# Expert tiles ordered by graph, and the last stage run inside the expert loop

**Profiler page.** One profiled execution on the slowest core, in us unless ns is written; L12 is line 12 of the kernel. 1 busy time (PEld: TensorE's weight loads), 2 busy tenths in 40 slices (PEclk: granted clock), 3 DMA queues, 4 the chain that ended last, 5 costly groups with the idle time before them and its releaser, 6 DMA issues.

```text
span 653.6 us, 12100 instructions
## 1 busy us (share of the span) xinstructions
PE 474.6 (73%) x2981; PEld 379.8 (58%) x2981; DVE 362.4 (55%) x1505; ACT 327.1 (50%) x934; POOL 366.4 (56%) x387
## 2 busy tenths in 40 slices
PE   4799999999999989632067777678766786746660
PEld 3477777776776767531066676678665785732220
DVE  3357888888888867563114333334333352333995
ACT  3687777777777776310034444344444453321443
POOL 3002477776677755577215555565555555652886
PEclk9999999999999999855568898897888888876996
DMA  6048333434333331112355545455554554506962
GB/s 201 16 161 277 98 115 113 114 114 119 114 114 113 99 102 34 34 37 81 103 131 163 145 136 162 139 160 145 168 148 126 156 151 146 153 8 209 287 188 88
DMA packets 89156, 84.45 MB, mean 129 GB/s; under 512 B 11192, under 2 KB 75616, under 8 KB 88960
## 3 DMA queue, kind: packets, MB, share of 16 engines
q1 hardware_dynamic: 78656, 65.95, 35.3%
q0 software_dynamic: 8704, 16.93, 7.5%
q10 hardware_dynamic: 1728, 0.80, 0.4%
HBM read 61.39 MB, written 23.28 MB: 130 GB/s over the span
## 4 chain that ended last, share of the span: by engine, by line
PE 38%; DVE 26%; another core or an unknown queue 12%; issue 9%; ACT 6%; POOL 4%; DMA 2%; SPq 1%; DVEq 1%; ACTq 1%; POOLq 0%
PE bank L848 10%; PE bank L841 8%; PE bank L718 3%; POOL final_rstd L502 3%; PE bank L726 3%; DVE bn L888 3%; DVE prob L904 2%; PE bank L748 2%; PE bank L835 2%; PE bank L708 2%; DVE final_var L1170 2%; DVE no_edge L882 2%; DVE y L1136 2%; DVE x_sb L933 2%
## 5 line engine op out<-in xcount | busy, mean ns | idle before, releaser
L494 POOL DMA_INDIRECT expert_results<-y,xg x144 | 142.5, 989 | 130.1 <-DVE y L1138 91.7
L453 POOL DMA_INDIRECT expert_bins<-row_out,slots x128 | 137.1, 1071 | 42.3 <-issue 33.3
L661 ACT ACTIVATE hidT<-bank,b_cols 128x128 f32<-128x128 f32 x288 | 92.1, 377 | 133.2 <-PE bank L841 65.0
L1136 DVE TENSOR_TENSOR y<-bank,b_all 128x128 f32<-128x128 f32 x144 | 41.4, 287 | 163.5 <-PE bank L848 81.1
L848 PE MATMUL bank<-w_sb,hidT 128*128 x576 | 106.0, 313 | 29.3 <-ACT hidT L661 25.0
L848 PEld LDWEIGHTS bank<-w_sb,hidT 128*128 128x128 f32 x576 | 88.5, 220 | 38.1 <-issue 38.1
L841 PE MATMUL bank<-xgT,w_cur 128*128 128x128 f32 x576 | 100.2, 302 | 6.8 <-issue 6.8
L841 PEld LDWEIGHTS bank<-xgT,w_cur 128*128 128x128 f32 x576 | 88.2, 219 | 7.9 <-issue 7.9
L726 PEld LDWEIGHTS bank<-vh,probT 128*128 128x128 f32 x512 | 65.8, 196 | 28.2 <-issue 13.9
L726 PE MATMUL bank<-vh,probT 128*128 128x128 f32 x512 | 70.9, 283 | 11.1 <-DVE probT L912 8.7
L835 PE MATMUL bank<-ident,xg 128*128 128x128 f32 x144 | 44.3, 308 | 39.6 <-DVE y L1136 26.4
(11 more groups left out here) (138 smaller groups left out, 785.0 us busy)
## 6 DMA issues: line engine op xcount, KB each, us to landing
w_cur<-in_L_ffn_w_dram SPq DMA_DIRECT2D x144, 128.0 KB
adj_sb<-in_adj_dram SPq DMA_DIRECT2D x16, 1024.0 KB
xg<-expert_bins SPq DMA_DIRECT2D x144, 65.0 KB
yy<-expert_results SPq DMA_DIRECT2D x16, 512.0 KB, 4.1
x_sb<-in_x_dram SPq DMA_DIRECT2D x16, 256.0 KB
out_dram<-x_sb SPq DMA_DIRECT2D x16, 256.0 KB, 2.2
expert_results<-y,xg POOLq DMA_INDIRECT x144
expert_bins<-row_out,slots POOLq DMA_INDIRECT x128
```

The source lines that it names most:

```text
L453: nc.gpsimd.indirect_dma_start(bins, bass.IndirectOffsetOnAxis(ap=slots[:, r, i, j:j + 1], axis=0), row_out[:, r, j, i, :], None).then_inc ...
L494: nc.gpsimd.indirect_dma_start(results, bass.IndirectOffsetOnAxis(ap=xg[:, t % XS, D:D + 1].bitcast(U32), axis=0), y[:, t % XS, :], None, ...
L661: r = nc.scalar.activation(hidT[:, t % NB, c * P:(c + 1) * P], hidden_of(t, c), ACT.Relu, bias=b1_cols[:, bass.ds(e * FC + c, 1)])
L1136: V.tensor_tensor(y[:, v, :], out_psum(t), b2_all[:, bass.ds(e * D, D)], ALU.add).then_inc(s_biased, 1)
```

**Starting point.**

| what | value |
| --- | --- |
| time, median of 3 runs | 653.31 us (653.11 to 654.05) |
| the profiled execution: its time, its span | 655.38 us, 653.6 us |
| PE busy over the span | 474.6 us (73%) |
| vector engine busy | 362.4 us (55%) |
| ScalarE busy | 327.1 us (50%) |
| GpSimd busy | 366.4 us (56%) |
| GpSimd instructions in 330 to 345 us, 345 to 360 us | 4, 10 |
| transfers' share in 450 to 480 us, in 620 to 630 us | 0.53, 0.89 |
| granted TensorE clock in 450 to 480 us, in 620 to 630 us | 0.92, 1.00 |

**Reference program.**

```python
x = x + gnn(layernorm(x), adj)          # per graph: masked softmax attention, two products, elu
u = layernorm(x)
topk_vals, topk_idx = top_k(u @ gate_w + gate_b, 2)
topk_w = softmax(topk_vals)
h = relu(einsum('bsh,ehf->bsef', u, w1) + b1)            # 16 experts, 128 -> 256
expert_out = einsum('bsef,efh->bseh', h, w2) + b2        # 256 -> 128
moe = sum(topk_w[..., None] * take(expert_out, topk_idx))
y = u + moe
out = x + (y - mean(y)) / sqrt(var(y) + eps) * gamma + beta
```

**Modification.** The table now makes one segment for each pair of graph and expert, in the order of the graphs: a tile belongs to the graph in which its first row lies. A graph is complete once its own segments and those tiles that began in earlier graphs are through, so graph g can be reloaded once tile 8 g + 22 and all before it are scattered. Graphs are numbered backwards in `expert_results`, and each scatter names only the part of it that isn't complete. From step 33 on, one graph of the last stage runs with every eight tiles, spread over the tiles by fixed offsets on each engine. The product with gamma moves from GpSimd to the vector engine, joined with the subtraction of the mean; the last product and sum are one instruction per 128 tokens there, and ScalarE does none of the last stage. Two banks of PSUM go to the last stage, six stay for the tiles, with products two steps apart in place of three. The tiles number 143, beta is added ahead of the loop, and the first eight loads of w1 are issued by ScalarE ahead of its part of the loop (before: the first twelve, by the queue of SyncE). The bias is added in place in PSUM.

```diff
@@ -36,16 +36,16 @@
     TU = 16
     XS = 16
     WS = 12
-    NB = 8
+    NB = 6
+    WF = 8
     XT = TOK * K // P + E
+    NT = XT - 1
     XC = 2
-    XB = 8
+    SEG = G * E
     XP = XT // XC
     assert XT % TU == 0
     TURNS = XT // TU
-    assert 2 * (TURNS - 1) == G
-    YB = 4
-    OB = 4
+    YB = 6
     VB = 4
     RB = 4
 
...
@@ -226,7 +229,7 @@
         res_v = results.rearrange("(g i p k) d -> g p i (k d)", g=G, p=P, k=K)
 
         def load_results(eng, g):
-            eng.dma_start(yy[:, g % YB, :, :], res_v[g]).then_inc(s_yy[g % YB], 16)
+            eng.dma_start(yy[:, g % YB, :, :], res_v[G - 1 - g]).then_inc(s_yy[g % YB], 16)
 
         def tile_at(array, k, i):
             t = k * TPG + i
@@ -292,7 +295,18 @@
                 if t % TU == TU // 2:
                     self.fetch(t // TU + 1)
 
-        LAG = 3
+        LAG = 2
+
+        LOAD_AT, SUM_AT, STATS_AT, CENTRE_AT, RSTD_AT, FINAL_AT, STORE_AT = 38, 41, 38, 39, 33, 42, 52
+
+        def graph_at(t, first):
+
+            return (t - first) // 8 if t >= first and (t - first) % 8 == 0 and (t - first) // 8 < G else None
+
+        def not_finished(t):
+
+            done = (t - E - 7) // 8 + 1 if t >= E + 7 else 0
+            return (G - done) * TPG * P * K
 
         def xT_of(t):
 
@@ -305,6 +319,10 @@
         def out_psum(t):
 
             return bank[t % NB][:, 3 * P:3 * P + D]
+
+        def sums_of(g):
+
+            return bank[NB + g % 2][:, :]
 
         def free_registers(eng, regs):
             for r in regs:
@@ -317,6 +335,9 @@
 
             if g >= 0:
                 eng.wait_ge(s_bin[g % RB], 16 * K * TPG * (g // RB + 1))
+
+        def load_expert(eng, e, t):
+            eng.dma_start(w1_cur[:, t % WS, :], w1[bass.ds(e, 1)].rearrange("a p f -> p (a f)")).then_inc(s_w1[t % WS], 16)
 
         block = ctx.enter_context(nc.Block())
 
...
@@ -371,41 +392,48 @@
             experts = TileNumbers(sp, expert_i, E - 1)
 
             def load_w1(t):
-                e = experts.of(t)
                 wait_for(sp, s_mm1, t - WS + 1)
-                sp.dma_start(w1_cur[:, t % WS, :], w1[bass.ds(e, 1)].rearrange("a p f -> p (a f)")).then_inc(s_w1[t % WS], 16)
-
-            for t in range(WS):
-                load_w1(t)
+                load_expert(sp, experts.of(t), t)
+
             starts.fetch(0)
+            experts.fetch(0)
+            out_v = out.rearrange("g (i p) d -> g p i d", p=P)
+
+            def store(g):
+                sp.wait_ge(s_fo, g + 1)
+                sp.dma_start(out_v[g], xg_of(g)).then_inc(s_out, 16)
+
+            def load_sums(g):
+                wait_for(sp, s_sum, g - YB + 1)
+                load_results(sp, g)
+
             sp.wait_ge(s_pad, 16 * E)
             for g in range(G - RB, G):
                 bin_wait(sp, g)
-            for t in range(XT):
+            for t in range(NT):
                 row = starts.of(t)
                 wait_for(sp, s_sc[t % XS], 16 * (t // XS))
                 sp.dma_start(xg[:, t % XS, :], bins[bass.ds(row, P), :]).then_inc(s_xg[t % XS], 16)
-                if t >= WS:
+                if t >= WF:
                     load_w1(t)
+                if graph_at(t, LOAD_AT) is not None:
+                    load_sums(graph_at(t, LOAD_AT))
+                if graph_at(t, STORE_AT) is not None:
+                    store(graph_at(t, STORE_AT))
                 starts.ahead(t)
                 experts.ahead(t)
 
-            for u in range(XS):
-                sp.wait_ge(s_sc[u], 16 * (XT // XS))
-            out_v = out.rearrange("g (i p) d -> g p i d", p=P)
-
-            for g in range(YB):
-                load_results(sp, g)
-            for g in range(G):
-                if g + YB < G:
-                    sp.wait_ge(s_sum, g + 1)
-                    load_results(sp, g + YB)
-                if g >= 3:
-                    sp.wait_ge(s_fo, g - 2)
-                    sp.dma_start(out_v[g - 3], xg_of(g - 3)).then_inc(s_out, 16)
-            for g in range(G - 3, G):
-                sp.wait_ge(s_fo, g + 1)
-                sp.dma_start(out_v[g], xg_of(g)).then_inc(s_out, 16)
+            loaded = (NT - 1 - LOAD_AT) // 8 + 1
+            stored = (NT - 1 - STORE_AT) // 8 + 1
+            first = NT - XS
+            for g in range(loaded, G):
+                for t in range(first, 8 * g + E + 7):
+                    sp.wait_ge(s_sc[t % XS], 16 * (t // XS + 1))
+                first = 8 * g + E + 7
+                load_sums(g)
+                store(stored + g - loaded)
+            for g in range(stored + G - loaded, G):
+                store(g)
             sp.wait_ge(s_out, 16 * G)
 
 
...
-            nc.gpsimd.iota(token2[:, :, :], [[1, K], [K * P, TILES]], base=0, channel_multiplier=K).then_inc(s_const, 1)
+            nc.gpsimd.iota(token2[:, :, :].rearrange("p k (g i) -> p k g i", g=G), [[1, K], [-K * N, G], [K * P, TPG]],
+                           base=K * N * (G - 1), channel_multiplier=K).then_inc(s_const, 1)
...
@@ -491,29 +520,20 @@
 
             def scatter_results(t):
                 pool.wait_ge(s_y, t + 1)
-                nc.gpsimd.indirect_dma_start(results, bass.IndirectOffsetOnAxis(ap=xg[:, t % XS, D:D + 1].bitcast(U32), axis=0),
-                                             y[:, t % XS, :], None, bounds_check=TOK * K - 1,
+                nc.gpsimd.indirect_dma_start(results[0:not_finished(t), :],
+                                             bass.IndirectOffsetOnAxis(ap=xg[:, t % XS, D:D + 1].bitcast(U32), axis=0),
+                                             y[:, t % XS, :], None, bounds_check=not_finished(t) - 1,
                                              oob_is_err=False).then_inc(s_sc[t % XS], 16)
-            for t in range(XT):
-                scatter_results(t)
 
             def final_power(g):
                 pool.wait_ge(s_fvar, g + 1)
                 nc.gpsimd.tensor_tensor(final_rstd[:, g % VB, :], final_var[:, g % VB, :], half[:, 0:TPG], ALU.pow).then_inc(s_frs, 1)
-
-            def gamma_product(g):
-                pool.wait_ge(s_fn, g + 1)
-                nc.gpsimd.tensor_tensor(outn[:, g % OB, :, :], outn[:, g % OB, :, :],
-                                        gamma_all[:, :].rearrange("p (a d) -> p a d", a=1).to_broadcast((P, TPG, D)),
-                                        ALU.mult).then_inc(s_fg, 1)
-            pool.wait_ge(s_late, 16 * LATE)
-            for g in range(G + 1):
-                if g < G:
-                    final_power(g)
-                if g >= 1:
-                    if g < G:
-                        pool.wait_ge(s_shift, g + 1)
-                    gamma_product(g - 1)
+            for t in range(NT):
+                scatter_results(t)
+                if graph_at(t, RSTD_AT) is not None:
+                    final_power(graph_at(t, RSTD_AT))
+            for g in range((NT - 1 - RSTD_AT) // 8 + 1, G):
+                final_power(g)
 
 
         @block.scalar
@@ -647,6 +667,8 @@
             act.wait_ge(s_late, 16 * LATE)
             act.wait_ge(s_b1_cols, 1)
             experts = TileNumbers(act, expert_i, E - 1)
+            for t in range(WF):
+                load_expert(act, experts.of(t), t)
 
             def x_copy(t):
                 act.wait_ge(s_tx, t + 1)
...
@@ -662,22 +684,12 @@
                                              bias=b1_cols[:, bass.ds(e * FC + c, 1)])
                 r.then_inc(s_hr, 1)
 
-            for step in range(XT + LAG):
+            for step in range(NT + LAG):
                 if step >= LAG:
                     hidden_relu(step - LAG)
                     experts.ahead(step - LAG)
-                if step < XT:
+                if step < NT:
                     x_copy(step)
-
-            def normalise(g):
-                act.wait_ge(s_shift, g + 1)
-                wait_for(act, s_fo, g - OB + 1)
-                for i in range(TPG):
-                    r = nc.scalar.activation(outn[:, g % OB, i, :], bank[4 + g % 4][:, i * P:(i + 1) * P], ACT.Identity,
-                                             bias=shift[:, g % VB, i:i + 1], scale=final_rstd[:, g % VB, i:i + 1])
-                r.then_inc(s_fn, 1)
-            for g in range(G):
-                normalise(g)
 
 
         @block.tensor
@@ -831,7 +843,7 @@
             def x_transpose(t):
 
                 pe.wait_ge(s_xg[t % XS], 16 * (t // XS + 1))
-                wait_for(pe, s_biased, t - NB + 1)
+                wait_for(pe, s_y, t - NB + 1)
                 nc.tensor.transpose(xT_of(t), xg[:, t % XS, 0:D], ident[:, :]).then_inc(s_tx, 1)
 
             def first(t):
@@ -849,23 +861,26 @@
                             w2_sb[:, bass.ds((e * FC + c) * D, D)], start=(c == 0), stop=(c == FC - 1))
                 m2.then_inc(s_mm2, 1)
 
-            for step in range(XT + 2 * LAG):
+            def sums(g):
+                pe.wait_ge(s_yy[g % YB], 16 * (g // YB + 1))
+                wait_for(pe, s_fo, g - 1)
+                for j in range(K):
```

(190 more changed lines are left out.)

10 lines of the change are left out of this document (5 added, 5 removed).

**Effect.** Run time went up by 2.6%.

The kernel got slower: 669.65 us (median of 9 runs, 666.76 to 672.54) against 653.01 us (10 runs), ratio 1.0262, 95% interval 1.0239 to 1.0284. The profiled execution has a span of 667.5 us.

A forecast was written before the change was run, and what follows sets the result against it. The prediction held the loop bound by no single engine. From 653.3 us it took 46 us off the end and added 23 us of charges, giving 630, or 625 with some added work hidden; range 602 to 647 us.

The forecast's parts named there:

- The end: After the last scatter's issue: 18 to 22 us stay, so about 46 us leave the end.
- Ahead of the loop: Before the first scatter: the longer table and the beta additions were charged 5 us.
- The loop: Between first and last scatter: added work fits partly into idle time, charged 20 us, less 2 us for one tile fewer.
- bound by no single engine: In the loop of about 250 us: no one engine sets its time; scatters hold GpSimd 184 us of it.
- The strongest way that I named for a slower end: In the loop: reloads, stores and shorter lag double the waits of unknown releaser, 59 us more, about 684 us; slower 0.09.
- the 20 us that I charged: In the loop: cost of the added power, sums, statistics, variance and products, partly hidden in idle time.
- the 5.5 that I estimated: On the vector engine in the loop: statistics, variance and two products add 5.5 us per eight tiles.
- my 625 us: Whole kernel: the predicted time with some of the added work hidden, range 602 to 647 us.

**Why the prediction was wrong.**

**Main cause.** In the changed kernel GpSimd comes to the power of a graph after scatter 33 + 8 g, and waits there, in order, for a variance that the vector engine makes only after tile 38 + 8 g: 117.3 us in 15 waits, all but 9.9 us of it in the loop. With the power moved behind scatter 40 + 8 g, and the final sum and the store eight tiles later, the kernel took 605.1 us, 7.4% less than before, and no such wait was left in the loop (8.7 us at the end). With the power alone put back to its place, sum and store still late, it took 668.8 us and the wait was 116.9 us. So the place of one 1.04 us instruction in one queue cost about 64 us and turned a gain of 48.6 us into a loss.

**The end: right.** I forecast that 46 us would leave the end, with 18 to 22 us left from the last scatter's start on. That stretch was 66.1 us before and 16.9 us after, so 49.2 us left.

**Ahead of the loop: wrong sign, small.** I charged 5 us for the longer table and the beta additions; the first scatter came 6.8 us earlier, at 333.0 us for 339.8. I had left out the queue of SyncE: before, twelve loads of w1 stood ahead of the first load of rows, which was issued at 330.6 us; with the first eight given to ScalarE it was issued at 323.1 us. The table was ready 1.8 us sooner too, and the beta additions ran beside the loads.

**The loop: the step that failed.** I priced the power (the inverse square root of a graph's variance, on GpSimd) at its duration, 1.5 us per eight tiles on GpSimd, some 24 us, and let it "fit partly into idle time"; for all added work I charged 20 us. From first to last scatter the loop grew by 69.9 us. The duration was harmless: the powers were busy 16.6 us in all. What I left out was where the instruction stands in an in-order queue and when its input comes. The diff showed it: the variance is made with tile 38 and the power is asked for after scatter 33. I took GpSimd's waits for y as free room (62.8 us), but a wait put ahead of scatters whose rows are ready is no use of that room. The Trainium skill says it in its page "PSUM — Partial Sum Buffer", section "Engine vs sequencer instructions": GpSimd's queue, like ScalarE's and the vector engine's, is strict first in, first out. The trace agrees: at 435.12 us a power ends a wait of 5.35 us, and eight scatters follow 0.2 to 0.3 us apart, their rows ready.

**Why that wait wasn't hidden.** The scatters that it kept back then ran in one piece: a power and eight scatters, 11.3 us, then a wait of 5.35 or 10.29 us, 38.2 us for 16 tiles against about 28 us before. ScalarE's waits for which the profile knows no releaser went from 46.4 to 95.3 us, and fell to 24.2 us with the power moved. A wait alone does harm: the kernel before with GpSimd made to wait ahead of every eighth scatter for four more tiles, with no work added, took 694.9 us, 40.8 us more. There the other engines got on slowly while scatters ran: from 400 to 610 us the vector engine made 38 tiles' results in the 125.3 us of runs of scatters, and 63 in the 84.7 us between them. And with the scatter taken from GpSimd, rows stored in order from ScalarE's queue and not at their tokens' places, the waits without a known releaser were gone and the kernel before took 591.1 us (one run), its loop 184.0 us for 246.4. I had called the loop bound by no single engine; it was GpSimd's scatters that held it up, so time taken from them was not free.

In the changed kernel the stretches between the runs are slow as well: from 396 to 644 us, 49 tiles in 130.6 us of runs and 55 in the 117.4 us between them. In the longer waits for the variance, 8.2 to 10.9 us, the granted clock of TensorE was 0.63 to 0.73, and the sums of a graph took it 2.3 to 3.6 us, for 1.9 at full clock; the variance waits for them. How much of the 69.9 us that makes, no run isolates. Late loads were not the way: a late scatter frees its row buffer late, but from 360 us on TensorE had no wait for a load of rows, neither in the changed kernel nor in the one with the wait alone.

**The strongest way that I named for a slower end was not it.** I gave 684 us by twice as many of the waits without a known releaser, from 12 MB of reloads and stores in the loop and from the shorter lag (products two steps apart, six banks). The vector engine's, from which I had worked that out, stayed near 60 us (59.0 and 61.2); ScalarE's did double, but not for these reasons: with all reloads and stores in the loop and the short lag, but the power late, the kernel took 605.1 us; the short lag and six banks alone, in the kernel before, cost 7.4 us (661.1 us).

**The size of the rest.** With the power late, first to last scatter took 254.9 us, 7.2 us over the kernel before, so the sums, statistics, products, reloads and stores did fit into the loop, better than the 20 us that I charged. (The vector engine's part was 3.7 us a graph in the changed kernel, for the 5.5 that I estimated.) Had the wait not been there, my 625 us would have been too high by 20.

**What to carry to other kernels.**

When work of another stage is put into a loop by fixed offsets, write beside each instruction of an in-order queue the tile after which its input exists and the tile after which the queue asks for it; where it asks first, price the wait and all that queues up behind it, not the instruction. An engine's idle time is room only for work whose inputs are there: the same power cost nothing visible seven scatters later. And where waits without a known releaser come with long runs of GpSimd scatters, suspect the scatters and try the loop without them before counting any engine's slack.

**What the runs showed of the hardware that was not expected.**

**Runs of scatters hold up the other engines.** In the kernel before, 24 of the 33 waits of the vector engine and ScalarE without a known releaser (335 to 588 us) end 1.0 to 1.4 us after the last of five or more scatters in a row. The timeline there (start, duration in us, idle time before and its releaser in brackets):

```profile
439.36 0.98 POOL L494 DMA_INDIRECT expert_results<-y,xg  x1 [0.30 <-issue]
...
441.47 0.29 DVE L1136 TENSOR_TENSOR y<-bank,b_all 128x128 f32<-128x128 f32 x1 [4.16 <-remote]
441.52 0.62 ACT L661 ACTIVATE hidT<-bank,b_cols 128x128 f32<-128x128 f32 x2 [2.75 <-remote]
...
442.06 0.28 DVE L1136 TENSOR_TENSOR y<-bank,b_all 128x128 f32<-128x128 f32 x1
442.18 0.65 ACT L661 ACTIVATE hidT<-bank,b_cols 128x128 f32<-128x128 f32 x2
...
442.84 0.68 ACT L661 ACTIVATE hidT<-bank,b_cols 128x128 f32<-128x128 f32 x2
```

The scatter ends at 440.34 us; at 441.5 us both engines start at once, and then have several tiles ready, one behind the other. With the results stored by plain transfers and not scattered by GpSimd no such wait is left from 360 us on, in two runs; in the one that issues them from ScalarE's queue the loop fell from 246.4 to 184.0 us, with a granted clock of 1.00 for 0.83 to 0.92 (360 to 510 us). The Trainium skill, "SBUF — State Buffer", section "SBUF: two separate sides", knows of contention on the engines' side only between GpSimd and the vector engine, and says that TensorE and ScalarE never wait there; so it gives no cause for what is seen here. By what path the scatters act, and whether TensorE then stands or only what it reports comes late, no run here shows.

**A small instruction was slow beside GpSimd.** final_var, 128x4 on the vector engine, took a mean of 936 ns in the last stage before, where GpSimd multiplied by gamma at the same time, and 169 ns in the loop of the changed kernel; the power took 1428 ns there and 1040 in the loop. The lines of the two kernels, in the stretches 583 to 654 us and 335 to 668 us (busy, mean ns, idle before):

```profile
L1170 DVE TENSOR_SCALAR final_var<-final_mv 128x4 f32<-128x4 f32 x16 | 15.0, 936 | 0.5
```

```profile
L1194 DVE TENSOR_SCALAR final_var<-final_mv 128x4 f32<-128x4 f32 x16 | 2.7, 169 | 0.5
```

The kernel before has it both ways. Its first two final_var, made before any product with gamma ran, took 0.17 us; the 14 others each started about 0.25 us after such a product had begun on GpSimd and ended 0.02 to 0.04 us after its end. The second and the third, with that product:

```profile
601.05 0.17 DVE L1170 TENSOR_SCALAR final_var<-final_mv 128x4 f32<-128x4 f32 x1
...
602.58 1.27 POOL L506 TENSOR_TENSOR outn<-outn,gamma_all 128x512 f32<-128x512 f32 x1 [0.27 <-DVE shift L1160]
602.83 1.05 DVE L1170 TENSOR_SCALAR final_var<-final_mv 128x4 f32<-128x4 f32 x1
...
```

So in this trace final_var stands until GpSimd's product is through, and alone it takes 0.17 us. The Trainium skill, "SBUF — State Buffer", section "SBUF: two separate sides", says that GpSimd and some vector instructions lock a pair of ports against each other for a whole instruction, which fits; the trace doesn't show the lock itself, and the longer power is not explained here.
